# Two transformer layers on one core: dense products of the attention streams gathered into longer runs on odd steps

## The edit

Which products are computed, their operands and their number stay the same; only their place in TensorE's order changes, with the lists that say which bank a job uses.

- Grouped stream, q and kv: before, each of the two steps of a pair had two parts (six matmuls); after, the odd step has all four (twelve) and the even step none.
- Grouped stream, output product: before, three, six and three matmuls on three steps in a row, four times in an iteration; after, twelve on the last of those steps. The last iteration has the same with closer steps.
- Transposes of q and k move from odd to even steps, those of q ahead of those of k, and swap banks accordingly.
- 16-head stream: before, three matmuls in each step; after, six in every odd step.

```diff
-    SIDE = {6: (("q", 0), ("q", 1), ("q", 2), ("n", 0), ("q", 3), ("n", 2), ("o", 0), ("t", 1), ("t", 2), ("o", 2), ("t", 5)),
-            7: (("kv", 0), ("kv", 1), ("kv", 2), ("n", 1), ("kv", 3), ("n", 3), ("t", 0), ("o", 1), ("t", 3), ("t", 4), ("o", 3))}
-    O_AT, LAST_O_AT = (17, 21, 25, 29), (18, 20, 22, 24)
-    T_AT, N_AT = (19, 21, 23, 25, 27, 29), (11, 13, 15, 17)
+    SIDE = {6: (("q", 0), ("q", 1), ("q", 2), ("n", 0), ("q", 3), ("n", 2), ("o", 0), ("t", 2), ("t", 3), ("o", 2)),
+            7: (("kv", 0), ("kv", 1), ("kv", 2), ("n", 1), ("kv", 3), ("n", 3), ("t", 0), ("t", 1), ("o", 1), ("t", 4), ("t", 5), ("o", 3))}
+    NQT = HC // 2
+    O_AT, LAST_O_AT = (19, 23, 27, 31), (19, 21, 23, 25)
+    T_AT, N_AT = (18, 20, 22, 24, 26, 28), (11, 13, 15, 17)
...
         for t in range(TT):
-            for z in range(2):
-                at_step[4 * t + z] += [("q", t, 2 * z), ("q", t, 2 * z + 1)]
-                at_step[4 * t + 2 + z] += [("kv", t, 2 * z), ("kv", t, 2 * z + 1)]
+            at_step[4 * t + 1] += [("q", t, k) for k in range(KT)]
+            at_step[4 * t + 3] += [("kv", t, k) for k in range(KT)]
         for n, s in enumerate(o_at):
-            at_step[s] += [("o", n, 0)]
-            at_step[s + 1] += [("o", n, 1), ("o", n, 2)]
-            at_step[s + 2] += [("o", n, 3)]
+            at_step[s] += [("o", n, k) for k in range(KT)]
...
                 elif kind == "t":
                     if n == 0:
+                        pe.wait_ge(s_qadd, TT * (i + 1))
+                    if n == NQT:
                         pe.wait_ge(s_kadd, 2 * TT * (i + 1))
-                    if n == GC:
-                        pe.wait_ge(s_qadd, TT * (i + 1))
...
                 if it is not None:
-                    heads_side(it, s // PARTS, s % PARTS)
+                    for k in (range(s % PARTS - 1, s % PARTS + 1) if s % 2 else ()):
+                        heads_side(it, s // PARTS, k)
```

More of the change, by code:

```diff
@@ L1213, in take_turn @@
                 src = bank[6 if ("t", n) in SIDE[6] else 7]
-                if n < GC:
-                    act.activation(kt[:, i % 2, n, :], src[:, :], ACT.Copy).then_inc(s_qt, 1)
+                if n >= NQT:
+                    act.activation(kt[:, i % 2, n - NQT, :], src[:, :], ACT.Copy).then_inc(s_qt, 1)
                 else:
-                    act.activation(qt[:, i % 2, n - GC, :], src[:, :], ACT.Copy, scale=HD ** -0.5).then_inc(s_qt, 1)
+                    act.activation(qt[:, i % 2, n, :], src[:, :], ACT.Copy, scale=HD ** -0.5).then_inc(s_qt, 1)
             def take(it, j):
@@ L1668, in gqa_side @@
                     if n == 0:
+                        pe.wait_ge(s_qadd, TT * (i + 1))
+                    if n == NQT:
                         pe.wait_ge(s_kadd, 2 * TT * (i + 1))
-                    if n == GC:
-                        pe.wait_ge(s_qadd, TT * (i + 1))
                     for t in range(TT):
-                        src = kn[:, t, n, :, :].rearrange("p d e -> p (d e)") if n < GC else \
-                            qn[:, t, (n - GC) * P:(n - GC + 1) * P]
+                        src = kn[:, t, n - NQT, :, :].rearrange("p d e -> p (d e)") if n >= NQT else \
+                            qn[:, t, n * P:(n + 1) * P]
                         mm = pe.transpose(bank[b][:, t * P:(t + 1) * P], src, ident[:, :])
```

## What the kernel has to compute

```python
q = (hs @ wq.T); k = (hs @ wk.T); v = (hs @ wv.T)     # grouped stream, with RoPE on q and k
probs = softmax(q @ k.T * scale, masked)
y = (probs @ v) @ wo.T
x = x + ga * y
# and for the 16-head streams, heads of 32:
q, k, v = h @ Wq, h @ Wk, h @ Wv
y = softmax(q @ k.T * scale, masked) @ v @ Wo
```

## Baseline

| what | before |
|---|---|
| time, median of 3 runs | 2607.7 us (2606.79 to 2611.9) |
| the profiled execution, its own time | 2618.2 us |
| span of its trace | 2616.4 us |
| granted TensorE clock, mean of the span | 0.969 |
| TensorE busy | 2472.2 us, 94% |
| VectorE busy | 1767.5 us, 68% |
| ScalarE busy | 1221.1 us, 47% |
| GpSimd busy | 838.7 us, 32% |

### One profiled run, no edit

How to read it: one execution, slowest core, us unless ns; L and a number is a source line. 1 busy time by engine, 2 the same in 40 slices (tenths; PEclk the granted TensorE clock), 3 DMA queues, 4 the chain that set the end, 5 groups by cost and what they waited for, 6 DMA issues and landing times. The chain is left out here.

```text
span 2616.4 us, 43152 instructions
## 1 busy us (share of the span) xinstructions
PE 2472.2 (94%) x13984; PEld 1570.2 (60%) x13984; DVE 1767.5 (68%) x4221; ACT 1221.1 (47%) x3459; POOL 838.7 (32%) x1251
## 2 busy tenths in 40 slices
PE   5799999999999999988999999999999999899997
PEld 3455666666666566554556556555555555788885
DVE  5577877887787878879387776868787775321221
ACT  2355544444444444445366666666665655111111
POOL 2233444444444344333134443433333433000000
PEclk8889999999999999998999999999999987999998
DMA  8234211222232122122222122221211242610110
GB/s 334 86 105 108 102 64 62 97 82 98 82 106 80 67 82 82 62 91 96 102 86 98 69 76 92 94 100 52 90 64 69 88 159 78 252 66 35 37 37 17
DMA packets 101613, 238.34 MB, mean 91 GB/s; under 512 B 19688, under 2 KB 23784, under 8 KB 96784
## 3 DMA queue, kind: packets, MB, share of 16 engines
q1 hardware_dynamic: 101392, 235.60, 25.4%
HBM read 155.28 MB, written 80.30 MB: 90 GB/s over the span
## 5 line engine op out<-in xcount | busy, mean ns | idle before, releaser
L348 POOL TENSOR_SCALAR lay_w<-lay_w,lay_rs 128x128 f32<-128x128 f32 (+3 forms) x1024 | 684.0, 677 | 1309.9 <-DVE lay_rs L301 1309.1
L335 ACT ACTIVATE lay_w<-bank,lay_nmax 128x128 f32<-128x128 f32 (+3 forms) x1024 | 540.5, 528 | 856.0 <-DVE lay_nmax L288 849.6
L288 DVE TENSOR_REDUCE lay_nmax<-bank 128x1 f32<-128x128 f32 (+3 forms) x1024 | 492.5, 482 | 394.6 <-PE bank L238 392.1
L250 PE MATMUL bank<-all_ident,lay_w 128*128 128x128 f32 x2560 | 476.6, 288 | 13.5 <-ACT lay_pt L318 9.6
L250 PEld LDWEIGHTS bank<-all_ident,lay_w 128*128 128x128 f32 x2560 | 298.1, 144 | 244.0 <-issue 164.0
L649 DVE SCALAR_TENSOR_TENSOR lay_lut_w<-lay_eq,lay_lut,lay_lut_w 128x528 f32<-128x528 bf16 x480 | 412.8, 860 | 1.7
L318 ACT ACTIVATE lay_pt<-bank 128x128 f32<-128x128 f32 (+3 forms) x768 | 319.6, 416 | 75.3 <-PE bank L250 74.7
L234 PE MATMUL bank<-lay_kt,lay_qt 64*128 64x128 f32 (+3 forms) x1024 | 238.0, 494 | 15.5 <-ACT lay_w L335 14.0
L1626 PE MATMUL bank<-lay_f_h,lay_f_w 128*128 128x512 f32 (+1 forms) x1056 | 249.9, 391 | 0.0
L234 PE MATMUL bank<-lay_m_kt,lay_m_qt 32*128 32x256 f32 (+3 forms) x1024 | 237.0, 493 | 4.6 <-ACT lay_w L335 4.2
L1626 PE MATMUL bank<-lay_m_h,lay_m_wqkv 128*128 128x512 f32 x768 | 235.6, 421 | 0.0
(11 more groups left out here) (154 smaller groups left out, 2959.2 us busy)
## 6 DMA issues: line engine op xcount, KB each, us to landing
h_work<-lay_hh SPq DMA_DIRECT2D x60, 512.0 KB, 3.0
lay_h<-h_work SPq DMA_DIRECT2D x15, 2048.0 KB, 7.8
x_work<-lay_x SPq DMA_DIRECT2D x24, 1024.0 KB, 4.7
lay_x<-x_work SPq DMA_DIRECT2D x24, 1024.0 KB, 5.8
w_work<-lay_lut_w SPq DMA_DIRECT2D x32, 528.0 KB, 3.1
lay_f_w<-w_work SPq DMA_DIRECT2D x11, 1536.0 KB, 13.0
lay_m_h<-h_work SPq DMA_DIRECT2D x8, 2048.0 KB, 7.9
lay_lut_w<-in_idx_dram SPq DMA_DIRECT2D x32, 264.0 KB, 3.4
```

The lines of the kernel that those rows point to most:

```text
L250: mm = pe.transpose(self.bank[self.TURNED[u % len(self.TURNED)]][:, to * P:(to + 1) * P], self.w[:, u % self.WR, m * P:(m + 1) * P], self. ...
L288: dve.tensor_reduce(self.nmax[:, u % self.SMALL:u % self.SMALL + 1], self.scores(u)[:, 0:n * P], AX, ALU.max, negate=True).then_inc(self.s ...
L335: act.activation(self.w[:, u % self.WR, 0:n * P], self.scores(u)[:, 0:n * P], ACT.Exp, bias=self.nmax[:, k:k + 1], accum_out=self.sums[:, ...
L348: pool.tensor_scalar(w, w, self.rs[:, k:k + 1], 1.0, ALU.mult, ALU.mult).then_inc(self.s_norm, 1)
```

## On the chip

Run time went up by 2.2%.

| what | before | after |
|---|---|---|
| time, median | 2609.3 us (4 runs, 2606.8 to 2611.9) | 2669.0 us (4 runs, 2663.6 to 2669.7) |
| ratio | | 1.0224, interval 1.0206 to 1.0242 |
| span of the profiled execution | 2616.4 us | 2667.3 us |
| granted TensorE clock, mean | 0.969 | 0.968 |
| TensorE busy | 2472.2 us, 94% | 2479.0 us, 93% |

The profiled execution of the kernel before took 2618.2 us, 9 us more than the median of its runs, and that of the kernel after 2669.4. So traces show a difference of 51 us where the medians differ by 60, and a few microseconds between two traces can be the spread of executions.

What follows compares the result with a forecast made beforehand. TensorE was taken to set the time where the change acts. From 2607.7 us, 51 us were taken off for 512 vanished dense runs and 10 us added for waits and uncovered grouped pairs: about 2567 us, range 2535 to 2601.

Steps and rivals of the forecast that it cites:

- TensorE bounds the streams: Both attention streams: TensorE is busy over 96% of a window at full clock, VectorE next at 75 to 78%.
- A run costs 0.08 to 0.18 us beyond its matmuls, 512 runs go, 51 us gained: Dense runs, both streams: entering and leaving cost, 41 to 92 us for 512 runs; taken at 0.10 us each.
- a new switch from transposes to values: Where values products stand between two transposes: it replaces the old switches, so the upper end, 92 us, is too much.
- Waits cost 10 us: Odd steps: normalised weights wanted 0.8 us sooner (16-head), up to 1.6 (grouped); 10 us covers this and uncovered grouped pairs.
- the normalised weights from GpSimd: Odd-step input wanted sooner by TensorE; the wait for it was nearly nil before, 2.1 us in all.
- The other side: 16-head stream: GpSimd chain without slack, half of 256 pairs wait 0.8 us, 100 us back, near 2657; slower: chance 0.07.

## Review

### Why the prediction was wrong

**The main cause.** The prediction gave 2567 us, 41 less than before; the kernel became 60 us slower (2609.3 to 2669.0 us, ratio 1.0224), for two reasons. Longer runs of dense matmuls save nothing here, because what the dense matmuls gain by having fewer entries is lost by the transposes that now have no dense matmul behind them. And with the runs in the odd step, the transposes and values products of that step are wanted before the other engines have their inputs ready. One run shows both: with the same long runs placed in the even step, ahead of the odd step's values and transposes, the kernel took 2615.9 us, 0.26% above the kernel before. In its trace the dense matmuls of the attention streams held TensorE 82.0 us less and the transposes of the weights 73.4 us more (held: from the start of a group to the start of the next, less recorded idle). The scores took 8.2 us more; why, no run tells. Held time in all was 2052.3 us against 2053.7 before, with 437 dense runs for 903, and recorded idle 83.1 us against 86.2. With the runs in the odd step idle was 130.1: of the 53 us that the streams grew, 44 are recorded idle, and 9 are held time. In those 9 us short waits are hidden too, and so is what it cost that TensorE stood at the lower granted clock (0.50) for 133 us of the streams and not 116.

The run with the even placement also left the transposes of q and k and the bank lists as they were before. No run tested their move alone, but in thirteen grouped iterations the idle time ahead of these transposes was 4.3 us before the change and 4.2 after.

**TensorE bounds the streams: right in the main.** In the kernel before it was idle for 86.2 of 2139.9 us of the streams. But its time still hung on the others: with VectorE's table lookup cut short and TensorE's program unchanged, that kernel took 83 us less, 2525.2 us.

**A run costs 0.08 to 0.18 us beyond its matmuls, 512 runs go, 51 us gained: the step that failed.** The first half was sized well: dense rows fell by 55.6 us over 467 fewer runs, 0.119 us each. The prediction then took it for the net gain. It had seen that a new switch from transposes to values would come where values stand between, and took a little off for it, but priced it as a fraction of what is saved. Its size is the same. In the changed kernel two transposes held TensorE 0.19 us when a dense matmul followed and 0.37 us when a values product followed (medians of 114 and 64 such pairs). In the kernel before nearly all transposes were of the cheap kind; after, they held 66.6 us more in all. Over one pair of steps of the 16-head stream, with one run of six in the even step in place of two of three, the dense matmuls gave 0.21 us and the transposes took 0.18. Net gain of the term: about zero, not 51 us.

That the time between two matmuls depends on more than the first of them agrees with the Trainium skill, "TensorE: Matmul & The Clock Gate", section "Back-to-back issue gap", by which the spacing in a real stream is set by weight loads and matmuls together. What in the handover from an fp32 transpose to an fp32r matmul saves the 0.18 us, no run here tells; it was measured, not explained.

**Waits cost 10 us: mis-sized by four times.** Recorded idle grew by 43.9 us. The reason given was the right one, that what stands in the odd step ahead of the dense run is wanted sooner, but it was looked for in one place, the normalised weights from GpSimd, and these gave only 8.6 us of it over the span (2.1 to 10.7). The largest waits of the steady grouped iterations were ahead of the first values product of a group, 0.64 and 0.80 us in each (1.24 and 0.80 in every fourth), where the kernel before had 0.57 and 0.16 at two other groups. That product needs a copy by VectorE, which stood in its queue behind 1.3 us of rotary products. Six dense matmuls, 1.57 us, had stood between and covered it before (both read where the lookup was cut short). With only these rotary products (and the addition on GpSimd that follows them) moved behind the copy, the changed kernel took 2656.0 us instead of 2669.0, and thirteen grouped iterations 931.9 us instead of 952.4. So these waits are a matter of order: who is queued ahead of whom when a cover is taken away. They are not a matter of load: with 15 of 16 terms of the table lookup on VectorE cut to 16 columns, the kernel before and the changed one both became faster, and the changed one stayed 46 us behind (2571.5 to 2525.2 us), with 44.9 us more idle. For the 16-head stream the same cause is argued, not shown by a run of its own: its idle time is 28.6 us before, 53.3 after and 21.0 with the long runs in the even step, but no single copy or norm was moved there. Cutting the lookup short did reduce its added idle, from 24.7 to 16.0 us, so load has a part in it there. The rows show the lost cover at one place, which recurs. Before:

```profile
1822.14 0.95 PE L1626 MATMUL bank<-lay_m_h,lay_m_wqkv 128*128 128x512 f32 x3
1823.39 0.66 DVE L324 TENSOR_TENSOR lay_m_ot<-bank,lay_m_ot 128x512 fp32r<-128x512 f32 x1
1824.11 0.66 PE L478 MATMUL bank<-all_ident,lay_x 128*128 128x128 f32 x4 [1.02 <-DVE lay_m_ot L324]
```

and after:

```profile
1863.07 0.66 DVE L324 TENSOR_TENSOR lay_m_ot<-bank,lay_m_ot 128x512 fp32r<-128x512 f32 x1
1863.79 1.11 PE L478 MATMUL bank<-all_ident,lay_x 128*128 128x128 f32 x4 [1.72 <-DVE lay_m_ot L324]
```

VectorE is done 2.91 us after the step's scores began in both kernels (1821.14 and 1860.82). TensorE stood ready 1.95 us after them before and 1.25 us after, because the run of three was gone from that step.

**The other side was named, and its time was near.** The prediction's strongest case for slower was half of the 16-head pairs waiting 0.8 us, 2657 us in all, with a chance of 0.07. The time ended 12 us beyond that, by another route: half of the loss lay in the grouped stream (with the change there alone 2638.1 us), and the waits that made the rest came from several engines, 44 us in all. Had the 51 us of gain been real, these waits would have eaten most of it and no more. Against the forecast the time was 102 us too long: 51 for the gain that was not there, 34 for waits beyond the 10 allowed, 9 of held time, and 8 that lie between the traces and the medians (the traced execution of the kernel before took 2618.2 us).

**What the rows of before could have told.** The timeline showed two transposes in 0.13 us ahead of a dense run, while the row gave them 0.38 us. That a group holds its engine for a third of its recorded length suggests that what stands behind it hides its end. A change that takes the thing behind away has to be charged for it.

### What to carry to other kernels

Price a switch by both sides: compare how long the group ahead of it and the group behind it hold the engine, for each neighbour that it can have, and sum over a whole cycle from scores to scores rather than over the rows that the change is about. Where one engine's work is moved in its order, list what loses its cover, and look at what is queued ahead of that input on the engine that delivers it; a wait total near zero only says that the cover was long enough. If work has to stand in long runs, put it between two things that wait for different inputs, as the run did that stood ahead of the odd step's values and transposes, and not behind both.

### What the hardware showed that was not expected

- Two fp32 transposes of 128x128 held TensorE 0.19 us ahead of a dense fp32r product and 0.37 us ahead of an fp32 values product, while their rows say 0.44 us in both cases; ahead of the fp32 transposes of q or k it was 0.27 us (median of 21 pairs). These followers differ in shape as well as in type, so which of the two sets the price is not shown.
- A wait could cost more than itself. At the same point of the 16-head stream TensorE waited 1.02 us before the change and 1.72 us after. Before, the granted clock stayed at 1.00 in the windows around it; after, it stood at 0.50, the lower level of 1.2 GHz, from 1864 to 1866 us, and six dense matmuls took 2.75 us instead of 1.64. It did not happen each time: of ten waits of 1.6 to 1.7 us between 1815 and 2190 us after the change, five lay next to a stretch at 0.50 and five did not. The windows of the kernel after:

```profile
1862.00:1864.00 2.00, 0.28 (x2) 0.22 (x2) 2.00 (x5) 1.53 (x6) 0.65 (x1) 0.95 0.00 0
1864.00:1866.00 2.00, 2.00 (x8) 1.81 (x8) 1.53 (x3) 1.03 (x2) 0.70 (x2) 0.50 0.00 0
1866.00:1868.00 2.00, 2.00 (x8) 1.06 (x7) 0.00 (x0) 1.55 (x5) 0.00 (x0) 0.70 0.02 4
```

- Recorded idle understates what a slow supplier costs: cutting the lookup's work on VectorE took 83 us off the kernel before (2608.4 to 2525.2 us), while recorded idle in the streams fell by 40 (86.2 to 46.2). Held time fell by about as much, 32 us of it in the groups of scores, though their matmuls were the same. GpSimd's normalisations became shorter too (677 to 606 ns in the mean), so what share is owed to which engine is open.
